# A perceiver block: linear attention of the second batch placed between projections, states in four PSUM banks, later splits of the experts' weights

**Profile.** One profiled execution on the slowest core, in us unless ns is written; L12 is line 12 of the kernel. 1 busy time (PEld: TensorE's weight loads), 2 busy tenths in 40 slices (PEclk: granted clock), 3 DMA queues, 4 the chain that ended last, 5 costly groups with the idle time before them and its releaser, 6 DMA issues.

```text
span 1497.4 us, 43050 instructions
## 1 busy us (share of the span) xinstructions
PE 1471.0 (98%) x19476; PEld 997.4 (67%) x19476; DVE 1338.8 (89%) x1068; ACT 1143.1 (76%) x1360; POOL 38.6 (3%) x49
## 2 busy tenths in 40 slices
PE   9999799999999999999999999999999999999998
PEld 6676466666666666666666666666666678877787
DVE  3867999999999999999999999999999997685666
ACT  3446699999999999999999999999999953134211
POOL 1010400000000000000000000000000000000000
PEclk9999999999999999999999999999999999999999
DMA  9838140000000000003000000000000020140001
GB/s 357 293 130 247 36 108 2 2 2 2 2 2 2 2 2 2 2 2 107 2 2 2 2 3 2 2 2 2 2 2 2 2 106 1 53 117 0 0 1 56
DMA packets 39052, 62.53 MB, mean 42 GB/s; under 512 B 3346, under 2 KB 14674, under 8 KB 38482
## 3 DMA queue, kind: packets, MB, share of 16 engines
q1 hardware_dynamic: 38868, 59.76, 12.3%
HBM read 51.27 MB, written 2.10 MB: 36 GB/s over the span
## 4 chain that ended last, share of the span: by engine, by line
PE 86%; DVE 9%; ACT 2%; issue 1%; DMA 1%; DVEq 0%; SPq 0%; ACTq 0%
PE psum L1667 29%; PE psum L1716 28%; PE psum L1462 11%; PE psum L1685 7%; PE psum L1490 4%; PE psum L1503 3%; DVE arena L1171 3%; DVE late_parts L924 1%; PE psum L1882 1%; PE psum L1884 1%; PE psum L1883 1%; DVE bn L890 1%; ACT arena L694 1%; DMA arena<-in_ctx_dram 1%; ACT arena L549 0%
## 5 line engine op out<-in xcount | busy, mean ns | idle before, releaser
L1171 DVE TENSOR_TENSOR arena<-arena 128x2048 bf16<-128x2048 f32 (+1 forms) x456 | 1010.9, 2288 | 9.1 <-ACT arena L694 8.8
L694 ACT ACTIVATE arena<-psum 128x1024 f32<-128x1024 f32 x1024 | 960.7, 1033 | 58.9 <-PE psum L1667 58.9
L1716 PEld LDWEIGHTS psum<-arena 128*128 128x128 bf16 x14560 | 565.3, 98 | 220.6 <-DVE arena L1171 8.3
L1667 PE MATMUL psum<-arena 98*128 98x512 f16 x2048 | 611.4, 379 | 5.6 <-ACT arena L694 4.1
L1716 PE MATMUL psum<-arena 128*128 128x65 f16 x14560 | 593.1, 193 | 3.2 <-DVE arena L1171 3.2
L1462 PE MATMUL psum<-late_parts 128*128 128x512 f32 x864 | 204.4, 392 | 2.4 <-DVE late_parts L924 2.4
L1667 PEld LDWEIGHTS psum<-arena 98*128 98x128 f16 x2048 | 130.6, 98 | 106.9 <-ACT arena L694 102.2
L1462 PEld LDWEIGHTS psum<-late_parts 128*128 128x128 f32 x864 | 160.6, 188 | 37.2 <-DVE late_parts L924 2.1
L1685 PE MATMUL psum<-arena,resid 128*33 128x512 f32 x448 | 117.9, 605 | 0.0
L940 DVE COPY arena<-psum 128x1024 f32<-128x1024 f32 x32 | 39.1, 1222 | 55.0 <-PE psum L1490 54.9
L860 ACT ACTIVATE arena<-psum 128x512 f32<-128x512 f32 x16 | 9.6, 598 | 89.2 <-PE psum L1462 89.2
(11 more groups left out here) (189 smaller groups left out, 667.5 us busy)
## 6 DMA issues: line engine op xcount, KB each, us to landing
arena<-in_ctx_dram SPq DMA_DIRECT2D x32, 1024.0 KB, 7.4
arena<-in_L_attn_w_qkv_dram SPq DMA_DIRECT2D x3, 1024.0 KB, 9.5
resid<-in_x_dram SPq DMA_DIRECT2D x4, 512.0 KB, 8.9
arena<-arena SPq DMA_DIRECT2D x8, 256.0 KB, 4.2
arena<-in_L_ffn_Wu_dram SPq DMA_DIRECT2D x8, 256.0 KB, 5.0
arena<-in_L_ffn_Wv_dram SPq DMA_DIRECT2D x8, 256.0 KB, 5.1
arena<-in_L_ffn_Wo_dram SPq DMA_DIRECT2D x2, 1024.0 KB, 9.5
out_dram<-resid SPq DMA_DIRECT2D x8, 256.0 KB, 2.2
```

The source lines that it names most:

```text
L694: nc.scalar.activation(place_of(g), psum[:, sl:sl + 2, :].rearrange("p a n -> p (a n)"), ACT.Exp, scale=SCALE).then_inc(s["exp_done"], 1)
L1171: nc.vector.tensor_tensor(prob_lo[:, first - 1:first - 1 + size].rearrange("p a n -> p (a n)"), both, hi, ALU.subtract).then_inc(s["lo_rea ...
L1667: last = nc.tensor.matmul(psum[:, 2 * (g % 2) + a, :], kparts[0:3 * DH + 2, first:first + P], qparts[0:3 * DH + 2, b * H + h, :], start=Tr ...
L1716: mm = nc.tensor.matmul(psum[:, 4 + n % 2, t * OC:(t + 1) * OC], lhs, v, start=first and a == 0 and t == 0 and part == 0, stop=False, skip ...
```

**Timings so far.**

| | us |
|---|---|
| median of three runs | 1499.58 |
| the profiled execution, its span | 1499.46, 1497.4 |
| busy over the span: TensorE, VectorE, ScalarE | 1471.0, 1338.8, 1143.1 |
| busy in 1310 to 1350: TensorE, VectorE, ScalarE | 37.27, 33.12, 16.03 |
| L549, ScalarE, normalization of 4 tiles, 1303 to 1352 | 3.1 |
| L815, ScalarE, 12 conversions of experts' weights | 6.7 |
| L822, ScalarE, 8 high parts of the attention | 4.7 |
| L890, VectorE, statistics of 8 tiles | 5.6 |
| L1336, VectorE, addition of 8 projections | 5.5 |

**Task.**

```python
x = x + xattn(layernorm(x), ctx)          # softmax attention over 16384 keys in all, 16 heads of 32
# linear attention
q, k, v = split(layernorm(x) @ w_qkv + b_qkv)
q, k = elu(q) + 1, elu(k) + 1
kv  = einsum('bhnd,bhne->bhde', k, v)      # the states
out = einsum('bhnd,bhde->bhne', q, kv) / (einsum('bhnd,bhd->bhn', q, k.sum(n)) + 1e-8)
x = x + out @ w_proj + b_proj
# top-2 of 8 experts, 512 -> 128 -> 512
y = layernorm(x)
u, v = y @ Wu[e], y @ Wv[e]
x = x + sum over e of gate[e] * ((silu(u) * v) @ Wo[e])
```

**Modification.** The eight states take four banks in turn. Attention and division of tiles 4 to 7 move from ahead of the projections to between them, and their two bank pairs become 2, 3 and 0, 1. The splits of experts 0 and 1 come later among the projections, that of expert 2 and the following ones an iteration later in the experts' loop; the conversions on ScalarE move accordingly.

```diff
+        linear_banks = (2, 0)
...
 # ScalarE
-            linear_high(0)
-            linear_high(1)
-            for t in (2, 3, 4):
+            for t in range(TT - 2):
                 linear_high(t)
-                expert_high(t - 2)
-            linear_high(5)
             batch_std(2, 0)
             normalize_tile(2, 0)
             normalize_tile(2, 1)
             linear_high(6)
+            expert_high(0)
             normalize_tile(2, 2)
+            linear_high(7)
             normalize_tile(2, 3)
-            linear_high(7)
-            expert_high(3)
+            expert_high(1)
             tokens_above(2, 0)
+            expert_high(2)
             batch_std(2, 1)
...
             sigmoid(1)
+            expert_high(3)
...
 # VectorE
-                ps = psum[:, i % 2, :]
+                ps = psum[:, q_banks[i % 4], :]
...
-            for t in range(TT):
-                if t == TT - 1:
-                    split_linear(0)
+            def linear_heads(t):
+
                 dve.wait_ge(s["la_mm"], t + 1)
-                sl = 2 * (t % 2)
+                sl = linear_banks[t % 2]
...
-            for t in range(TT):
-                if t:
-                    split_linear(t)
-                    add_projection(t - 1)
-                    dve.wait_ge(s["proj_added"], t)
-                    if t == LT:
-                        link(statistics(t - 1))
-                        batch_statistics(2, 0)
-                    else:
-                        statistics(t - 1)
-                if 2 <= t <= 3:
-                    split_expert(t - 2)
-                if t == LT:
+            for t in range(LT):
+                linear_heads(t)
+                if t >= 2:
+                    split_linear(t - 2)
+            for t in range(TT - 1):
+                add_projection(t)
+                dve.wait_ge(s["proj_added"], t + 1)
+                if t == LT - 1:
+                    link(statistics(t))
+                    batch_statistics(2, 0)
+                else:
+                    statistics(t)
+                if t + LT < TT:
+                    linear_heads(t + LT)
+                if t + 2 < TT:
+                    split_linear(t + 2)
+                if t == LT - 1:
                     batch_middle(2, 0)
-                if t == LT + 1:
-                    split_expert(2)
+                if t >= LT + 1:
+                    split_expert(t - LT - 1)
             tokens_below(2, 0)
             add_projection(TT - 1)
...
-                if i % 2 == 1 and 3 <= (i + 5) // 2 < E:
-                    split_expert((i + 5) // 2)
+                if i % 2 == 1 and (i + 3) // 2 < E:
+                    split_expert((i + 3) // 2)
...
 # TensorE
-                if i >= 2:
-                    pe.wait_ge(s["state_done"], i - 1)
+                if i >= 4:
+                    pe.wait_ge(s["state_done"], i - 3)
...
-            pe.wait_ge(s["state_done"], 2 * DC)
...
-            for t in range(TT):
+            def attend_linear(t):
+
+                if t < 3:
+                    pe.wait_ge(s["state_done"], (DC, DC + 2, 2 * DC)[t])
                 if t >= 2:
                     pe.wait_ge(s["la_done"], t - 1)
...
-                if t >= TT - 2:
-                    turn_linear(t - (TT - 2))
+
+            for t in range(LT):
+                attend_linear(t)
+                if t >= 2:
+                    turn_linear(t - 2)
...
-            for t in range(2, TT):
-                project(t - 2)
-                turn_linear(t)
+            for t in range(TT - 2):
+                project(t)
+                if t + LT < TT:
+                    attend_linear(t + LT)
+                turn_linear(t + 2)
             project(TT - 2)
             transpose_tokens(2, 0)
             project(TT - 1)
```

More of the change, by code:

```diff
@@ L1809, in _ @@
                 pe.wait_ge(s["qkv_vdone"], (b + 1) * LT)
-                if i >= 2:
-                    pe.wait_ge(s["state_done"], i - 1)
+                if i >= 4:
+                    pe.wait_ge(s["state_done"], i - 3)
                 for t in range(LT):
-                    last = nc.tensor.matmul(psum[:, i % 2, 0:P + 1], kf[:, b * LT + t, c * P:(c + 1) * P],
+                    last = nc.tensor.matmul(psum[:, q_banks[i % 4], 0:P + 1], kf[:, b * LT + t, c * P:(c + 1) * P],
                                             vf[:, b * LT + t, c, :], start=(t == 0), stop=(t == LT - 1))
                 last.then_inc(s["state_mm"], 1)
-            pe.wait_ge(s["state_done"], 2 * DC)
             def turn_linear(t):
@@ L1829, in _ @@
                 for c in range(DC):
-                    last = nc.tensor.matmul(psum[:, 2 * (t % 2) + c // 2, (c % 2) * (P + 4):(c % 2 + 1) * (P + 4)],
+                    last = nc.tensor.matmul(psum[:, linear_banks[t % 2] + c // 2, (c % 2) * (P + 4):(c % 2 + 1) * (P + 4)],
                                             qf[:, c, t * P:(t + 1) * P], state[:, (t // LT) * DC + c, :],
```

**After the run.** The edit hardly moved the run time (-0.21%).

The kernel takes 1496.45 us after the change (median, 1495.57 to 1497.62) against 1499.58 us before. The ratio is 0.9979, 95% interval 0.9973 to 0.9986, so it is faster by 3.1 us (2.1 to 4.0). The profiled execution took 1496.23 us; its span is 1494.2 us, with TensorE busy for 1473.5 us, VectorE for 1338.8 and ScalarE for 1143.0.

What follows compares the result with a forecast made beforehand. VectorE and TensorE were taken to limit in turn; VectorE's late block lets the last addition start 1.7 us earlier, leaving about 1.8 us of gain: 1497.7 us, 8 times in 10 between 1495.7 and 1499.2.

Steps and rivals of the forecast that it cites:

- Start about 1.8 us sooner, carried to the end: At the first head division: starts about 1.8 us earlier, near 1310.7, with about 1.8 us remaining at the end.
- the wait of 1.22 us at the third state: Before the third state: this wait goes, since four states of the first batch no longer need VectorE.
- TensorE mostly waits under the first divisions: From 1312.54 to 1321.57: seven head divisions of 1.29 us each fill VectorE while TensorE mostly waits.
- TensorE's stretch of projections, 31 us, its last projection 3.6 us sooner: Eight projections, four attentions, six turns and the token transposes take 31 us; last projection ends near 1347, 3.6 us earlier.
- The 1.1: Attentions between projections: each of four costs TensorE about 1.1 us, from 9.0 over eight tiles.
- VectorE's late block holds the last addition, which gains only 1.7 us: Tile 7's split through the token split ends near 1349; the last addition starts 1.7 us earlier than 1350.76.
- The way to slower: ScalarE's conversions hold tile 7's split some 3 us longer: addition after 1351, about 1501 us; slower by over 0.2% 0.05.
- What the addition gains reaches the end: From the last addition, one chain leads into the TensorE-limited experts, so the addition's shift should reach the end.
- later splits in the experts' loop cost nothing: In the experts' loop: later expert splits keep an iteration's slack and cost nothing.

**Why the prediction was right on the side and in the range, and where its sum was off.**

**The main cause.** The kernel became faster (1499.58 to 1496.45 us) chiefly because the linear attention starts earlier: the states no longer wait for VectorE at the third one, and an attention no longer waits for the masking of every state. With this alone the kernel took 1497.16 us against 1499.27 us for the kernel before, measured beside it, 2.1 of the 3.1 us. Of the 2.24 us by which the first division moved, 1.45 came from the four banks (undone in the whole change, the last addition came 1.46 later) and 0.79 are left for the finer waits. Moving attentions and splits among the projections brought the last addition another 1.24 us forward; 0.72 of these were lost behind it, and 0.52 reached the logits of batch 1. Counted from the first state these logits moved by 2.72 us in all; the other 0.47 us by which the profiled spans differ lie ahead of the first state and are not explained.

**Start about 1.8 us sooner, carried to the end: right, a little small.** It was 2.24 us, and with the start alone 2.20 arrived at the last addition. The prediction named only the wait of 1.22 us at the third state, which was worth 1.45 us. That TensorE mostly waits under the first divisions was a misreading without a part in the sum: it is busy for 8.10 of the 9.03 us from 1312.54 to 1321.57, at the pace that VectorE sets.

**TensorE's stretch of projections, 31 us, its last projection 3.6 us sooner: mis-sized.** It took 30.3 us (1314.60 to 1344.89), and the last projection ended 5.4 us sooner counted from the first state (48.68 to 43.31). An attention between two projections takes 0.90 us of the chain and not 1.1. The 1.1 was a group's busy time over its eight tiles, and rows overlap: after the change the row of the attention at 1317.44 is 1.06 us long, but the turn behind it starts 0.90 us later, at 1318.34.

**VectorE's late block holds the last addition, which gains only 1.7 us: the mechanism was right, its start mis-sized.** The block (split of tile 7, two experts' splits, an addition with statistics, low parts of batch 0) did hold the addition 1.96 us behind the end of its projection. With the split of expert 1 moved to where VectorE waits for ScalarE, the addition started 1.81 us sooner and the kernel took 1494.62 us. The block lasted 7.9 us (1338.92 to 1346.85), as the sum had it, 1341 to 1349. But it began at 1338.92, which is 1339.4 on the clock of the kernel before, so the addition gained 3.44 us. The way to slower, ScalarE's conversions holding the split of tile 7 for some 3 us, came in small: VectorE waited 0.28 us for ScalarE there.

**What the addition gains reaches the end: wrong.** This is the step that failed. Of the 3.44 us, 0.72 were lost before the logits of batch 1. The prediction saw that TensorE would wait for VectorE there, but took the wait as free. It cost the clock: behind 2.19 us without a matmul the granted clock went to 0.50, and the twelve matmuls of the first logits took 4.15 us instead of 2.77. With nine matmuls whose result nothing reads in that gap, the clock stayed at 1.00, the logits took 2.77 us again, and those of batch 1 started 0.74 us sooner. Of TensorE's loss of 1.38 us (4.15 - 2.77), the 0.66 that do not show took the place of a wait of 0.71 us for ScalarE that the kernel before has there. Where the clock held, the chain behind the addition was as predicted: from the addition to the logits of batch 1 it is 11.07 to 11.08 us in four kernels, and 11.80 and 11.82 in the two in which the clock fell.

**The forecast as a whole.** It was 1497.7 us, a gain of 1.9, most likely within 0.2%; the measured gain is 3.1 us, 0.21%, at that very line and inside the range. The addition was put 1.7 us too late and the loss by the clock was left out, so the two errors partly cancelled; that the total came so near is in part luck. That later splits in the experts' loop cost nothing was right: from the logits of batch 1 to the output product of expert 0's second batch, at 1379.44 before and 1376.22 after, it is 17.60 and 17.57 us, and from there to the end of the span 117.96 and 117.98.

**What to carry to other kernels.**

Reordering that lets one engine run ahead is worth what its partner can follow: look for a block of work on the other engine just ahead of the next handover, and put what isn't needed yet (here 1.9 us of weight splitting) where that engine waits anyway. A wait of TensorE of some 2 us ahead of a dense stretch can have a second price in the clock, so read the granted clock microsecond by microsecond behind every new wait. Take the price of a step in a chain from the starts of its neighbours, not from a group's busy time.

**What the runs showed of the hardware.**

In the whole change the granted clock fell behind a wait of TensorE of 2.19 us. With the states put back into two banks it fell behind one of 2.21 us, and the same twelve matmuls took 4.13 us (1348.74 to 1352.87). It did not fall behind the wait of 1.22 us at the states of the kernel before, nor behind the 0.40 us that are left with the split of expert 1 moved. It stayed at 1.00 through the wait and for about the first microsecond of work, so that the cost stands in rows behind the wait and not in it.

The length of the last wait doesn't settle whether the clock falls. Far ahead of the change, where both kernels do the same work, the trace of the kernel before (first row) has it at 1.00 throughout, behind a wait of 2.05 us (ahead of the matmuls at 185.45) too; in the trace after (second row) it fell at about 174.0 us, 1.3 us behind a wait of 1.51 us and within one of 0.68 us, and came back at about 184.3:

```profile
170.00:180.00 10.00, 6.76 (x32) 2.40 (x31) 9.63 (x18) 8.76 (x17) 9.63 (x6) 1.00 0.01 2
...
170.00:180.00 10.00, 7.80 (x27) 2.14 (x25) 9.63 (x16) 6.96 (x15) 9.63 (x6) 0.70 0.01 2
```

Nor does the fall come in every execution. With the states in two banks three of the ten executions have a mean granted clock of 1.000, where the spell at 0.50 alone would make it 0.999, and took 1496.93 to 1497.61 us; the seven below that took 1497.69 to 1498.90. What else decides it isn't shown here.

At 0.50 the weight loads of those matmuls, one for each 512 columns, are 0.43 us apart, as the timeline of the kernel after shows; projections at 1.00 take 2.76 us for twelve, 0.23 each:

```profile
1349.52 0.13 PEld L1466 LDWEIGHTS psum<-late_parts,gate_lo 128*8 128x8 f32 x1 [0.30 <-issue]
...
1349.95 0.13 PEld L1466 LDWEIGHTS psum<-late_parts,gate_lo 128*8 128x8 f32 x1 [0.30 <-issue]
```

The Trainium skill, on the page "TensorE: Matmul & The Clock Gate", section "Wait — 56ns, not 53.3ns?", gives 426.7 ns between starts of matmuls of 512 columns at 1.2 GHz and 215.7 ns at 2.4 GHz. The trace agrees with the first (0.43 us); at the full clock it shows 0.23 us, a little more. The idle time of 0.30 us that the profile puts down to "issue" goes with the half clock: a load of 0.13 us and 0.30 idle make up the 0.43 us, and at 1.00 the same loads of the kernel before have no such wait (eight in 1.70 us, from 1350.34). That each load waits for the matmul ahead of it, and not for a slow queue, fits this but isn't shown apart.
